# Counting beside the two GAT gathers: 6 and 7 long steps a chunk with two sets of buffers, in place of 25 and 21 short ones with one

## The diff under test

The counting of both GAT gathers moves to long steps and to two sets of buffers. Beside the first gather a step covers 20 columns (once a chunk, the directly counted ones) or 21 columns (five times); the four one-hot instructions of a step have 128x2560 and 128x2000, or 128x2688 and 128x2100 elements, in place of 128x640 and 128x500. Beside the second a step covers up to 15 columns, seven steps a chunk; the PSUM tile becomes 2048 wide and doubled, while the comparing instructions keep their sizes. Steps are unrolled within a chunk on both engines. The gathers, the scans and the stores are not touched.

```diff
+def histogram_steps():
+    size = -(-SC // 5)
+    steps = [(0, DC, True)] + [(at, min(size, CH - at), False) for at in range(DC, CH, size)]
+    return steps, max(n for _, n, _ in steps)
...
-    oh_lo = [c.sb(f"{name}_oh_lo{o}", [P, GRP, P], BF16) for o in range(2)]
-    oh_hi = [c.sb(f"{name}_oh_hi{o}", [P, GRP, NT], BF16) for o in range(2)]
+    steps, most = histogram_steps()
+    oh_lo = [[c.sb(f"{name}_oh_lo{o}{b}", [P, most, P], BF16) for b in range(2)] for o in range(2)]
+    oh_hi = [[c.sb(f"{name}_oh_hi{o}{b}", [P, most, NT], BF16) for b in range(2)] for o in range(2)]
...
-    def vector(v, ch, i, q):
-        at = bass.ds(i * CH + q * GRP, GRP)
-        v.wait_ge(used, i * NG + q + 1)
+    def vector(v, ch, i, q, b):
+        start, n, _ = steps[q]
+        at = bass.ds(i * CH + start, n)
+        v.wait_ge(used, i * len(steps) + q + 1)
         for o, (lo, hi) in enumerate(digits_of):
-            v.tensor_tensor(oh_lo[o][:, :, :], bc(lo[:, at], [P, GRP, P], 2),
-                            bc(k.iota[:, :], [P, GRP, P], 1), ALU.is_equal).then_inc(ready, 1)
-            v.tensor_tensor(oh_hi[o][:, :, :], bc(hi[:, at], [P, GRP, NT], 2),
-                            bc(k.iota[:, 0:NT], [P, GRP, NT], 1), ALU.is_equal).then_inc(ready, 1)
+            v.tensor_tensor(oh_lo[o][b][:, 0:n, :], bc(lo[:, at], [P, n, P], 2),
+                            bc(k.iota[:, :], [P, n, P], 1), ALU.is_equal).then_inc(ready, 1)
+            v.tensor_tensor(oh_hi[o][b][:, 0:n, :], bc(hi[:, at], [P, n, NT], 2),
+                            bc(k.iota[:, 0:NT], [P, n, NT], 1), ALU.is_equal).then_inc(ready, 1)
...
+    def tensor(pe, i, q, b):
+        start, n, direct = steps[q]
+        pe.wait_ge(ready, (i * len(steps) + q) * 4 + 4)
+        for o in range(2):
+            for g in range(n):
+                mm = pe.matmul(acc[2 if o and direct else o][:, 0:NT], oh_lo[o][b][:, g, :], oh_hi[o][b][:, g, :],
+                               start=False, stop=True, skip_group_check=True)
         mm.then_inc(used, 1)
...
+class LongSteps:
+    def vector_chunk(self, v, ch, i, b):
+        for q in range(self.steps):
+            self.vector(v, ch, i, q, (b * self.steps + q) % 2)
+
+    def tensor_chunk(self, pe, i, b):
+        for q in range(self.steps):
+            self.tensor(pe, i, q, (b * self.steps + q) % 2)
...
                 def chunk(i, b, j):
-                    side.vector_groups(v, ch, i)
+                    side.vector_chunk(v, ch, i, b)
...
-    pB = c.ps(name + "_pB", [P, 1024])
+    per = 3
+    steps = -(-SG // per)
+    pB = [c.ps(f"{name}_pB{b}", [P, 2048]) for b in range(2)]
...
+    def vector(v, ch, i, q, b):
+        n = len(groups(q)) * GRP
+        ch(v.tensor_copy(src_f[:, 0:n], k.src_i[:, bass.ds(i * CH + DC + q * per * GRP, n)]))
+        v.wait_ge(rowed, i * steps + q + 1)
+        for a, group in enumerate(groups(q)):
+            for g in range(GRP):
+                e = a * GRP + g
+                ins = v.scalar_tensor_tensor(out=junk[g][:, :], in0=pB[b][:, a * GRP * P:(e + 1) * P],
+                                             scalar=src_f[:, e:e + 1], in1=k.earlier[:, (GRP - 1 - g) * P:],
+                                             op0=ALU.is_equal, op1=ALU.mult, accum_out=k.cnt5[:, g:g + 1])
+                ch.loose(ins)
+            ch.wait()
+            ch(v.tensor_copy(k.rank[:, bass.ds(i * CH + DC + group * GRP, GRP)], k.cnt5[:, :]))
+        v.sem_inc(used, 1)
```

More of the change, by code:

```diff
@@ L681, in vector_first @@
         v.memset(zeros[:, :], 0.0).then_inc(zero_made, 1)
-        for o in range(2):
-            v.memset(oh_lo[o][:, :, :], 0.0).then_inc(cleared, 1)
-        v.wait_ge(cleared, 2)
-    def vector(v, ch, i, q):
-        at = bass.ds(i * CH + q * GRP, GRP)
-        v.wait_ge(used, i * NG + q + 1)
+        v.memset(oh_lo[0][0][:, 0:2, :], 0.0).then_inc(cleared, 1)
+        v.wait_ge(cleared, 1)
+    def vector(v, ch, i, q, b):
+        start, n, _ = steps[q]
+        at = bass.ds(i * CH + start, n)
+        v.wait_ge(used, i * len(steps) + q + 1)
         for o, (lo, hi) in enumerate(digits_of):
-            v.tensor_tensor(oh_lo[o][:, :, :], bc(lo[:, at], [P, GRP, P], 2),
-                            bc(k.iota[:, :], [P, GRP, P], 1), ALU.is_equal).then_inc(ready, 1)
-            v.tensor_tensor(oh_hi[o][:, :, :], bc(hi[:, at], [P, GRP, NT], 2),
-                            bc(k.iota[:, 0:NT], [P, GRP, NT], 1), ALU.is_equal).then_inc(ready, 1)
+            v.tensor_tensor(oh_lo[o][b][:, 0:n, :], bc(lo[:, at], [P, n, P], 2),
+                            bc(k.iota[:, :], [P, n, P], 1), ALU.is_equal).then_inc(ready, 1)
+            v.tensor_tensor(oh_hi[o][b][:, 0:n, :], bc(hi[:, at], [P, n, NT], 2),
+                            bc(k.iota[:, 0:NT], [P, n, NT], 1), ALU.is_equal).then_inc(ready, 1)
     def vector_last(v):
-        v.wait_ge(used, NCH * NG + 1)
+        v.wait_ge(used, NCH * len(steps) + 2)
         for o in range(3):
@@ L700, in tensor_first, with __init__ @@
     def tensor_first(pe):
-        pe.wait_ge(cleared, 2)
+        pe.wait_ge(cleared, 1)
         for o in range(3):
-            mm = pe.matmul(acc[o][:, 0:NT], oh_lo[0][:, 0, :], oh_lo[0][:, 1, 0:NT], start=True, stop=True,
+            mm = pe.matmul(acc[o][:, 0:NT], oh_lo[0][0][:, 0, :], oh_lo[0][0][:, 1, 0:NT], start=True, stop=True,
                            skip_group_check=True)
-        mm.then_inc(used, 1)
[L707 to L716, removed]
+        mm.then_inc(used, 2)
+    def tensor(pe, i, q, b):
[5 more added lines that the diff above has]
+                               start=False, stop=True, skip_group_check=True)
+        mm.then_inc(used, 1)
+    return LongSteps(vector, tensor, len(steps), 0, vector_first=vector_first, vector_last=vector_last,
+                     tensor_first=tensor_first, scalar=scalar)
+class LongSteps:
+    def __init__(self, vector, tensor, steps, chained, vector_first=None, vector_last=None, tensor_first=None,
+                 scalar=None):
+        none = lambda eng: None
+        self.vector, self.tensor, self.steps, self.chained = vector, tensor, steps, chained
+        self.vector_first, self.vector_last = vector_first or none, vector_last or none
+        self.tensor_first, self.scalar = tensor_first or none, scalar or none
+    def vector_chunk(self, v, ch, i, b):
[4 more added lines that the diff above has]
+            self.tensor(pe, i, q, (b * self.steps + q) % 2)
 class Side:
@@ L728, in __init__ @@
         self.tensor_first, self.scalar, self.tensor_rows = tensor_first or none, scalar or none, tensor_rows
[L730 to L742, removed]
 def gat_gather(k, name, table, F, heads, edges, maxes, carry, side):
@@ L784, in chunk @@
                     v.wait_ge(scanned, i + 1)
-                over_chunks(v, chunk, ch, 1 + heads + side.groups * side.steps)
+                over_chunks(v, chunk, ch, 1 + heads + side.chained)
                 side.vector_last(v)
@@ L790, in _ @@
                 side.tensor_first(pe)
-                over_chunks(pe, lambda i, b, j: side.tensor_groups(pe, i))
+                over_chunks(pe, lambda i, b, j: side.tensor_chunk(pe, i, b))
             @block.scalar
@@ L983, in count_in_group @@
 def count_in_group(k, c, name):
-    pB = c.ps(name + "_pB", [P, 1024])
+    per = 3
+    steps = -(-SG // per)
+    pB = [c.ps(f"{name}_pB{b}", [P, 2048]) for b in range(2)]
     junk = [c.sb(f"{name}_junk{g}", [P, (g + 1) * P]) for g in range(GRP)]
-    src_f = c.sb(name + "_src_f", [P, GRP])
+    src_f = c.sb(name + "_src_f", [P, per * GRP])
     rowed, used = c.sem(name + "_rowed"), c.sem(name + "_used")
[L993 to L1011, removed]
+    def groups(q):
+        return range(q * per, min(SG, (q + 1) * per))
+    def vector(v, ch, i, q, b):
[12 more added lines that the diff above has]
+        v.sem_inc(used, 1)
@@ L1012, in tensor @@
+    def tensor(pe, i, q, b):
+        pe.wait_ge(used, i * steps + q + 1)
+        for e in range(len(groups(q)) * GRP):
+            at = bass.ds(i * CH + DC + q * per * GRP + e, 1)
+            pe.matmul(pB[b][:, e * P:(e + 1) * P], k.src_lo[:, at].to_broadcast([P, P]), k.ident_b[:, :],
                       start=True, stop=False)
-            mm = pe.matmul(pB[:, g * P:(g + 1) * P], k.src_hi[:, at].to_broadcast([P, P]), k.ident128_b[:, :],
+            mm = pe.matmul(pB[b][:, e * P:(e + 1) * P], k.src_hi[:, at].to_broadcast([P, P]), k.ident128_b[:, :],
@@ L1014, in tensor @@
                            start=False, stop=True)
         mm.then_inc(rowed, 1)
-    return Side(vector, tensor, 1 + GRP, [(DG, NG, False)], tensor_first=lambda pe: pe.sem_inc(used, 1))
+    return LongSteps(vector, tensor, steps, steps + SG * (GRP + 1), tensor_first=lambda pe: pe.sem_inc(used, 2))
 def count_before_group(k, c, name, q0, groups, table_in):
```

## The program it belongs to

```python
def _gat_layer(x, src, dst, W, a_s, a_d, b, heads, outc):
    h = (x @ W).reshape(N, heads, outc)
    alpha_s = (h * a_s).sum(-1)
    alpha_d = (h * a_d).sum(-1)
    e = jax.nn.leaky_relu(alpha_s[src] + alpha_d[dst], SLOPE)
    m = jax.ops.segment_max(e, dst, num_segments=N)
    p = jnp.exp(e - m[dst])
    z = jax.ops.segment_sum(p, dst, num_segments=N)
    alpha = p / (z[dst] + 1e-16)
    out = jax.ops.segment_sum(h[src] * alpha[:, :, None], dst, num_segments=N)
    return out.reshape(N, heads * outc) + b
```

## The kernel as it stood

| what | value |
|---|---|
| median of the timed runs | 33046.1 us |
| the profiled execution: its own time | 33070.26 us |
| its span | 33068.5 us |
| first GAT gather, first to last of its indirect DMAs | 211.0 to 4398.7 us |
| second GAT gather, first to last | 6146.9 to 10138.8 us |
| mean of one gather instruction on GpSimd, first / second GAT layer | 1006 / 944 ns |
| longest of them, first / second GAT layer | 1589 / 971 ns |
| the same for the first gather of the third layer (`c1c_G`), mean / longest | 1374 / 8800 ns |
| busy share of the span: GpSimd / VectorE / TensorE matmul | 69% / 49% / 41% |

### One profiled run, no edit

One profiled execution on the slowest core, in us unless ns is written; L12 is line 12 of the kernel. 1 busy time (PEld: TensorE's weight loads), 2 busy tenths in 40 slices (PEclk: granted clock), 3 DMA queues, 4 the chain that ended last, 5 costly groups with the idle time before them and its releaser, 6 DMA issues. The chain is left out here.

```text
span 33068.5 us, 271822 instructions
## 1 busy us (share of the span) xinstructions
PE 13637.2 (41%) x71326; PEld 10442.2 (32%) x71326; DVE 16303.9 (49%) x34865; ACT 2588.6 (8%) x3901; POOL 22810.5 (69%) x20450
## 2 busy tenths in 40 slices
PE   2111100211110377775666534444444441666663
PEld 1111100211110266664555423232322321444442
DVE  4444438344443677774777634444443433444442
ACT  0000000000000000000000001111111110333320
POOL 5777740577774388885888767777777774677772
PEclk5555555555555588886888756666666665777775
DMA  2111113111112211111111110000000002000001
GB/s 54 16 16 16 16 17 137 18 29 26 26 26 73 83 32 31 32 28 22 31 32 32 24 15 11 14 11 14 11 14 11 14 10 59 17 15 15 16 11 55
DMA packets 1088987, 932.94 MB, mean 28 GB/s; under 512 B 580668, under 2 KB 1031892, under 8 KB 1063892
## 3 DMA queue, kind: packets, MB, share of 16 engines
q1 hardware_dynamic: 440100, 695.25, 7.1%
q0 software_dynamic: 646368, 201.76, 6.4%
q10 hardware_dynamic: 1872, 28.29, 0.2%
HBM read 497.08 MB, written 426.83 MB: 28 GB/s over the span
## 5 line engine op out<-in xcount | busy, mean ns | idle before, releaser
L493 POOL DMA_INDIRECT se_G<-tab,se_stage x3125 | 3325.6, 1064 | 1038.1 <-issue 1018.0
L493 POOL DMA_INDIRECT g1g_G<-tab,g1g_stage x3125 | 3144.7, 1006 | 1037.6 <-issue 1018.5
L1100 POOL DMA_INDIRECT messages<-pe_M,pe_rstage x2625 | 3201.7, 1220 | 860.0 <-issue 791.5
L493 POOL DMA_INDIRECT g2g_G<-tab,g2g_stage x3125 | 2949.0, 944 | 1037.4 <-issue 1018.4
L1100 POOL DMA_INDIRECT messages<-se_M,se_rstage x2625 | 3052.0, 1163 | 870.7 <-issue 792.4
L493 POOL DMA_INDIRECT c1c_G<-tab,c1c_stage x2125 | 2919.5, 1374 | 659.0 <-issue 640.1
L493 POOL DMA_INDIRECT c2c_G<-tab16b,c2c_stage x2125 | 2884.1, 1357 | 659.0 <-issue 640.1
L1497 PE MATMUL se_pTV<-ident,se_pair 128*32 128x128 f32 x3125 | 541.2, 314 | 4236.7 <-DVE se_pair L1404 4236.5
L711 PE MATMUL g1gh_acc<-g1gh_oh_hi,g1gh_oh_lo 128*128 128x100 bf16 x6250 | 634.2, 284 | 3486.9 <-DVE g1gh_oh_hi L692 3486.9
L1011 PE MATMUL g2gh_pB<-ident_b,src_lo 128*128 128x128 bf16 x2625 | 667.9, 286 | 3246.4 <-DVE rank L1004 3204.8
L1214 PE MATMUL c2cm_acc<-c2cm_hot,c2cm_part 128*128 128x512 f32 x6500 | 1715.1, 424 | 547.3 <-DVE c2cm_hot L1205 547.3
(11 more groups left out here) (594 smaller groups left out, 33547.2 us busy)
## 6 DMA issues: line engine op xcount, KB each, us to landing
scans<-g1w_W SPq DMA_DIRECT2D x25, 3187.5 KB, 9.9
c1cm_row<-match SPq DMA_DIRECT2D x500, 128.0 KB, 3.0
c2cm_row<-match SPq DMA_DIRECT2D x500, 128.0 KB, 3.0
edges<-g2g_G SPq DMA_DIRECT2D x25, 2062.5 KB
g2w_G<-edges SPq DMA_DIRECT2D x25, 2062.5 KB, 11.6
scans<-g2w_W SPq DMA_DIRECT2D x25, 2062.5 KB, 7.3
g1g_G<-tab,g1g_stage POOLq DMA_INDIRECT x3125, 2.4
g2g_G<-tab,g2g_stage POOLq DMA_INDIRECT x3125
```

The source lines that it names most:

```text
L493: g.indirect_dma_start(out=G[b][:, t, :], out_offset=None, in_=table, in_offset=bass.IndirectOffsetOnAxis(ap=stage[b][:, t:t + 1], axis=0) ...
L1100: g.indirect_dma_start(out=view, in_=M[b][:, DC + t, :], in_offset=None, out_offset=bass.IndirectOffsetOnAxis(ap=stage[b][:, t:t + 1], axis=0)
```

## Measured

New time over old: 1.0171, so slower.

The changed kernel takes 33615.01 us (median of 8 runs, 33593.69 to 33648.59) against 33046.13 us before (8 runs on the same chips): a ratio of 1.0171, 95% interval 1.016 to 1.0182. It is 569 us slower; the forecast was 33630 us.

What follows compares the result with a forecast made beforehand. GpSimd was taken to bound both GAT gathers. Beside the first, the loss grows from 194 to 775 us, +580 on 33046.13; beside the second, nothing: 33630 us, 33480 to 34050 in 8 cases of 10.

Steps and rivals of the forecast that it cites:

- two places in the old timeline: A gather at 2303.73, 0.23 us too long, and a scatter at 20307.62, taking 1.85: each as if awaiting a VectorE instruction's end.
- every second one (+960): First GAT gather: one gather let in per two one-hot ends, losing 46 us a chunk, +960 us in all.
- The way to the other side: One-hots beside first gather: hold bounded at some 0.2 us per instruction, about 150 us back, 32900 us; faster: chance 0.07.

## Afterwards

### Why the prediction was right

**The main cause.** The change gave each VectorE instruction that builds the one-hot tiles four times as many elements (128x640 in 820 ns became 128x2688 in 2958 ns), and a gather on GpSimd, which is one indirect DMA instruction, waits until such an instruction ends when it meets one. The gathers' busy time in that stage grew by 596 us, and the kernel by 569. Two runs show the cause from both sides. With the long steps, the second set of buffers and the unrolled code kept, and only these instructions cut back to 5 columns, the kernel took 32673 us, where the kernel before took 32739 on the same chip: the loss was gone. With their length kept and one of their two inputs moved from SBUF to PSUM it took 32580 us, and the mean gather fell from 1197 ns to 947.

**What bounds the stage.** The prediction said that GpSimd sets the pace in both GAT gathers and that the waits between VectorE and TensorE, which the change removes, lie off the path. This held: VectorE's idle time for gathers rose from 1630 to 3206 us while the stage grew. Putting the pause for TensorE back (long instructions, one set of tiles) changed the loss in the stage only from 791 to 825 us.

**How a gather is held up.** The prediction read from two places in the old timeline that a gather or scatter, about 0.13 us after its start, waits for the end of a VectorE instruction with two inputs in SBUF. Two places are thin ground for a rule, but it held. In the changed kernel a gather that began at 2329.58 us took 2.56 us, 1.62 more than usual; the same sum ends its wait at 2331.33, where the one-hot instruction that began at 2328.38 and took 2.95 us ended. The Trainium skill, page "SBUF — State Buffer", section "Who interferes with whom", has this as a rule: VectorE and GpSimd share one pair of SBUF ports under an exclusive lock, and a VectorE instruction with two SBUF inputs contends with a GpSimd instruction that reads SBUF; one with at most one SBUF input does not, unless it runs in one of VectorE's 2-port performance modes. A gather takes its row numbers from an SBUF tile (`g1g_stage`). By that rule the long one-hots stop the gathers and the version with PSUM does not; the traces agree, 1197 against 947 ns. The comparing instructions beside the second gather, which read one input from PSUM, agree as well: mean 944 ns before and after. The same section of the Trainium skill also says that a `tensor_tensor` was not seen to stall a DMA; here the measurement differs, for each of the 600 long ones held up an indirect DMA.

**Where the rule as read falls short.** Two SBUF inputs are not the only thing that holds a gather up. In the kernel before, beside a gather of a later layer (`c1c_G`), VectorE runs 13 instructions with one SBUF tensor input back to back, each about 0.48 us long:

```profile
11410.42 5.23 DVE L1205 TENSOR_SCALAR c1cm_hot<-c1cm_row,c1cm_first 128x512 fp32r<-128x512 f16 x13
11411.72 4.05 POOL L493 DMA_INDIRECT c1c_G<-tab,c1c_stage  x1 [0.30 <-issue]
```

That gather is 3.11 us longer than 0.94, so it waited over several of them and did not get in at the first end; the longest one there takes 8.80 us. Whether these instructions run in one of the excepted modes no trace shows. The prediction didn't need this, since no such row of one-input instructions runs beside the GAT gathers.

**The size.** The sum said: 24 one-hot instructions in about 61 us of each chunk let one gather through each, so 61 - 24 x 1.25 = 31 us are lost per chunk, 775 us in all against 194 before, +580. The terms held one by one: the instructions took 2.96 and 2.35 us where up to 3.0 and 2.3 were estimated, and the 24 of a chunk took 61.1 us. Measured from the busy time of the gathers: 3740.7 - 3125 x 0.944 = 791 us lost, 195 before, +596; the stage grew by 596.5 and the median run by 569. That GpSimd gets in at every end, not at every second one (+960), was the open point: the prediction had a sum for both, but gave no reason for its choice. The trace after has 600 gathers longer than 1.25 us for 600 one-hot instructions. That the median came within 15 us of the forecast is in part luck: the stage lost 16 us more than the sum, and the rest of the kernel, which wasn't in it, came out 27 us lower.

**The second gather.** Nothing was expected there and nothing came: 3992 us from first to last, before and after. With the short steps put back beside the first gather and the long ones left beside the second, the kernel was no slower than before, 32682 against 32739 us.

**The way to the other side.** The strongest reason given for a faster kernel, which had 7 cases in 100, was that the hold might be limited to some 0.2 us per instruction. The longest gather after the change, 3414 ns, waited 2.47 us, so there is no such limit.

**What stays open.** In the stage of another later layer (its gathers are `se_G`), whose code is the same everywhere, the kernels differ by up to some 90 us, and GpSimd's scatters are where the traces show it (2992 to 3069 us busy). This may be why the run with the short steps put back came out 57 us below the kernel before, and why the 185 us won in the stage with PSUM gave 158 us in all; there is no trace of the kernel before on that chip to tell. Nor was it tried whether a pause between all the long instructions, or another order of them, would let more than one gather through, or what the input in PSUM gives with the short instructions: no run says whether the long steps are worth anything once nothing is held up.

### What to carry to other kernels

When GpSimd issues DMAs beside VectorE, count not how busy VectorE is but how long each instruction with two SBUF inputs lasts against the pace of the issues, here one in 1.25 us. With instructions of 0.67 and 0.82 us a gather that was held mostly lost 0.08 to 0.45 us; with instructions of 2.35 and 2.96 us back to back, each instruction's end let one gather through. Fusing short instructions into long ones on an engine with idle time can then slow the engine that sets the pace. Look at one-input instructions too, where the timeline shows long DMA issues beside them. Moving one small, often-read input to PSUM took the waits away here without making VectorE slower: 32580 us against 32739, the fastest of the kernels run on that chip.

### What the runs showed of the hardware that was not expected

VectorE hardly pays when the two meet: the 128x2688 one-hot took 2958 ns where it stopped a gather each time and 2944 ns with one input in PSUM, a difference of 14 ns, while the gathers it met took up to 2.5 us longer.

The gathers fall into step with VectorE. With pieces of 5 columns and hardly a pause a gather came every 1.33 us, the pace of one pair of pieces, and each waited 0.08 us, although undisturbed they come every 1.25. Such a regular small wait in a timeline (1.02 us, 1.02, 1.02) is a sign of one engine holding up another outside of any semaphore: in the list of waits GpSimd's gathers wait for "issue" alone, 1018.5 us before and 1019.0 after.
